# Attention kernel: the values product takes its PSUM bank from the shared ring of four, and z is rounded between the narrow exponentials

**Profiler page.** How to read it: one execution, slowest core, us unless ns; L and a number is a source line. 1 busy time by engine, 2 the same in 40 slices (tenths; PEclk the granted TensorE clock), 3 DMA queues, 4 the chain that set the end, 5 groups by cost and what they waited for, 6 DMA issues and landing times. The chain is left out here.

```text
span 1635.7 us, 24987 instructions
## 1 busy us (share of the span) xinstructions
PE 1359.8 (83%) x8579; PEld 1116.3 (68%) x8579; DVE 919.2 (56%) x2631; ACT 722.8 (44%) x1900; POOL 452.1 (28%) x568
## 2 busy tenths in 40 slices
PE   5889999999964099999999606889989899996785
PEld 4667777777754088899999605667777677774464
DVE  4777777777774001011101055777777777786877
ACT  4556566566641022222222204545555555554753
POOL 2633232232221600011121253522212212222442
PEclk9999999999985599999999857989999999998798
DMA  6520000000011234545554222000000000002000
GB/s 137 143 93 1 14 1 2 1 2 1 2 70 54 103 128 143 203 174 178 190 185 172 83 83 88 17 1 2 1 1 1 1 1 1 2 1 59 1 26 26
DMA packets 60660, 97.78 MB, mean 60 GB/s; under 512 B 27037, under 2 KB 50490, under 8 KB 54554
## 3 DMA queue, kind: packets, MB, share of 16 engines
q1 hardware_dynamic: 48634, 53.62, 10.7%
q0 software_dynamic: 8112, 41.91, 7.4%
q10 hardware_dynamic: 3792, 0.67, 0.3%
HBM read 83.86 MB, written 19.45 MB: 63 GB/s over the span
## 5 line engine op out<-in xcount | busy, mean ns | idle before, releaser
L647 POOL TENSOR_TENSOR att_probs<-att_probs,att_rsum 128x384 f32<-128x384 f32 x320 | 215.8, 700 | 653.2 <-DVE att_rsum L874 653.2
L732 ACT ACTIVATE att_probs<-att_s,att_negmax 128x256 f32<-128x256 f32 (+3 forms) x512 | 263.6, 527 | 147.9 <-DVE att_negmax L869 147.4
L1407 ACT ACTIVATE ex_a<-ex_h,g_small 128x256 f32<-128x256 f32 x184 | 87.3, 474 | 324.4 <-PE ex_h L1478 324.4
L1426 DVE TENSOR_SCALAR ex_t<-ex_t,g_small 128x256 f32<-128x256 f32 x46 | 22.9, 539 | 349.6 <-DMA g_small<-small_rows,g_owner 202.6
L1069 PE MATMUL att_ring<-ident,att_probs 128*128 128x128 f32 x1280 | 182.7, 283 | 36.9 <-DVE att_pT L893 24.9
L1478 PE MATMUL ex_h<-ex_t,g_w 128*128 128x256 f32 x736 | 209.1, 408 | 1.1 <-DVE ex_t L1426 1.1
L1069 PEld LDWEIGHTS att_ring<-ident,att_probs 128*128 128x128 f32 x1280 | 137.9, 142 | 84.7 <-DVE att_pT L893 32.7
L1478 PEld LDWEIGHTS ex_h<-ex_t,g_w 128*128 128x128 f32 x736 | 190.5, 331 | 6.4 <-DVE ex_t L1426 1.5
L1491 PE MATMUL ex_y<-g_w,ex_a 128*128 128x256 f32 x736 | 188.5, 379 | 0.0
L744 ACT ACTIVATE att_pT<-att_ring 128x512 f32<-128x512 f32 (+1 forms) x192 | 100.1, 556 | 132.4 <-PE att_ring L1069 132.4
L1086 PE MATMUL att_z<-att_pT,att_v 128*64 128x256 f32 (+1 forms) x1536 | 154.3, 350 | 0.0
(11 more groups left out here) (292 smaller groups left out, 2694.8 us busy)
## 6 DMA issues: line engine op xcount, KB each, us to landing
g_w<-in_L_ffn_fc_w SPq DMA_DIRECT2D x16, 1024.0 KB, 5.3
ex_rows<-sent_rows SPq DMA_DIRECT2D x23, 256.0 KB, 2.9
made_rows<-ex_y SPq DMA_DIRECT2D x23, 256.0 KB, 2.1
x_sb<-in_x SPq DMA_DIRECT2D x4, 512.0 KB, 6.0
out<-x_sb SPq DMA_DIRECT2D x4, 512.0 KB, 2.9
sent_rows<-in_x SPq DMA_DIRECT2D x1, 1792.0 KB, 22.4
c_rows<-in_ctx SPq DMA_DIRECT2D x3, 512.0 KB, 5.3
g_small<-small_rows SPq DMA_DIRECT2D x8, 134.0 KB, 5.3
```

Of the source, the lines that this page charges most:

```text
L647: pool.tensor_tensor(prob_tile(j, h), prob_tile(j, h), rsum[:, j, h:h + 1].to_broadcast([P, width[j]]), ALU.mult).then_inc(pool_norm_ready, 1)
L732: act.activation(prob_tile(j, h), s_ps[i % 2][:, h, 0:width[j]], ACT.Exp, bias=negmax[:, j, h:h + 1], accum_out=sums[:, j, h:h + 1], scale ...
L1407: act.activation(a_sb[:, n % RING, :], h_ps[n % 4][:, 0:BLOCK], ACT.Gelu_apprx_tanh, bias=g.b1(j, s)).then_inc(a_ready, 1)
```

**Old kernel.**

| what | before |
| --- | --- |
| time, median of 3 runs | 1637.39 us (1635.62 to 1637.81) |
| the profiled execution: time, span | 1637.59 us, 1635.7 us |
| busy: TensorE (PE), VectorE (DVE), ScalarE (ACT), GpSimd (POOL) | 83%, 56%, 44%, 28% |
| PE busy, 300 to 400 us (causal attention) | 97.55 of 100 us |
| PE busy, 1120 to 1220 us (banded attention) | 91.78 of 100 us |
| granted TensorE clock in these two stretches | 1.00 and 0.95 of full speed |

**Task.**

```python
q, k, v = u @ W_Q, ctx @ W_K, ctx @ W_V                     # u = layernorm(x); the first attention adds biases
scores = einsum('bqhe,bkhe->bhqk', q, k) / 8
scores = where(mask, scores, IGNORE)                        # causal in the first, |i - j| <= 128 in the second
pattern = softmax(scores, axis=-1)
z = einsum('bkhe,bhqk->bqhe', v, pattern)
x = x + einsum('bqhe,hed->bqd', z, W_O)                     # the first adds b_O
```

**Patch.**

`z_ps` is given up and the ring gets a fourth bank. The values product of pair `n - 1` becomes a job `Z` of the ring, in `queue()` just ahead of the turns of pair `n`; it waits for the job four places ahead of it, and the job four places behind it waits for `z_lo`. On ScalarE the copy `z_hi` moves from behind the exponentials of the last block (`i` = 3) to between those of `i` = 2 and `i` = 3. On VectorE `z_lo` moves from behind the last reciprocal (and, in the banded attention, the normalisation of the last block) to between the reciprocals of `i` = 2 and `i` = 3.

```diff
--- before.py
+++ after.py
@@ -469,12 +469,15 @@
                 jobs.append(("CT", b + 1, CT_AT.index(p)))
             if b + 1 < B and p in UT_AT:
                 jobs.append(("UT", b + 1, UT_AT.index(p)))
+            if n >= 1:
+                jobs.append(("Z", n - 1))
             jobs += [("T", n, q) for q in t_of[0] + t_of[1]]
-        return jobs + [("T", N - 1, q) for q in t_of[2] + t_of[3]] + [("O", n, a) for n in (N - 2, N - 1) for a in range(2)]
+        return jobs + [("T", N - 1, q) for q in t_of[2] + t_of[3]] + \
+            [("O", N - 2, 0), ("O", N - 2, 1), ("Z", N - 1), ("O", N - 1, 0), ("O", N - 1, 1)]
 
     ring_jobs = queue()
     turn_number = {job: k for k, job in enumerate(ring_jobs)}
-    RING = 3
+    RING = 4
 
     with ExitStack() as ctx:
         sb = lambda n, s, d: ctx.enter_context(nc.sbuf_tensor(f"{tag}_{n}", s, d))
@@ -498,7 +501,6 @@
         z_hi, z_lo = sb("z_hi", [P, S], F32R), sb("z_lo", [P, S], F32R)
         s_ps = [ctx.enter_context(nc.psum_tensor(f"{tag}_s{i}", [P, 2, BANK], F32)) for i in range(2)]
         ring = [ctx.enter_context(nc.psum_tensor(f"{tag}_ring{i}", [P, BANK], F32)) for i in range(RING)]
-        z_ps = ctx.enter_context(nc.psum_tensor(f"{tag}_z", [P, BANK], F32))
 
         const_step, const_ready = sem("const_step"), sem("const_ready")
         unit_loaded, bias_loaded = [sem(f"unit_loaded{i}") for i in range(len(units))], sem("bias_loaded")
@@ -541,7 +543,7 @@
             elif kind == "UT":
                 pe.wait_ge(ut_ready, 2 * n + ring_jobs[k][2] + 1)
             else:
-                pe.wait_ge({"Q": q_ready, "K": k_ready, "V": v_ready}[kind], n + 1)
+                pe.wait_ge({"Q": q_ready, "K": k_ready, "V": v_ready, "Z": z_ready}[kind], n + 1)
 
         def wait_unit(eng, kind, half):
             i = units.index((kind, half))
@@ -734,7 +736,7 @@
 
                 def z_of(n):
                     act.wait_ge(pv_done, n + 1)
-                    copy_hi(z_hi[:, :], z_ps[:, :], bias[:, 2, n % NP:n % NP + 1] if biased else None, z_hi_ready)
+                    copy_hi(z_hi[:, :], bank_of("Z", n)[:, :], bias[:, 2, n % NP:n % NP + 1] if biased else None, z_hi_ready)
 
                 def turn_of(n, q):
                     if q not in act_turns:
@@ -783,9 +785,9 @@
                     if b + 1 < B and p in UT_AT:
                         ut_of(b + 1, UT_AT.index(p))
                     exp_of(n, 2)
-                    exp_of(n, 3)
                     if n >= 1:
                         z_of(n - 1)
+                    exp_of(n, 3)
                     for q in t_of[0] + t_of[1]:
                         turn_of(n, q)
                 for q in t_of[2] + t_of[3]:
@@ -883,7 +885,7 @@
 
                 def z_of(n):
                     dve.wait_ge(z_hi_ready, n + 1)
-                    sub_hi(z_lo[:, :], z_ps[:, :], bias[:, 2, n % NP:n % NP + 1] if biased else None, z_hi[:, :], z_ready)
+                    sub_hi(z_lo[:, :], bank_of("Z", n)[:, :], bias[:, 2, n % NP:n % NP + 1] if biased else None, z_hi[:, :], z_ready)
 
                 def turn_of(n, q):
                     if q not in dve_turns:
@@ -953,11 +955,11 @@
                     max_of(n, 2)
                     max_of(n, 3)
                     rsum_of(n, 2)
+                    if n >= 1:
+                        z_of(n - 1)
                     rsum_of(n, 3)
                     if TPB - 1 in dve_norms:
                         norm_of(n, TPB - 1)
-                    if n >= 1:
-                        z_of(n - 1)
                     for q in t_of[0] + t_of[1]:
                         turn_of(n, q)
                     if p == 1 and b >= 1:
@@ -1083,7 +1085,7 @@
                     todo = both[:2] + [x for x in todo if len(x[1]) == 1] + both[2:]
                     for s, (t, js, h) in enumerate(todo):
                         c0, c1 = P * (js[0] % 2), P * (js[-1] % 2) + P
-                        last = pe.matmul(z_ps[DH * h:DH * h + DH, 2 * P * g + c0:2 * P * g + c1],
+                        last = pe.matmul(bank_of("Z", n)[DH * h:DH * h + DH, 2 * P * g + c0:2 * P * g + c1],
                                          v[:, t, DH * (head + h):DH * (head + h) + DH], pT[:, h, slots.index((g, t)), c0:c1],
                                          start=(opens and s < 2), stop=(s >= len(todo) - 2), skip_group_check=True)
                     return last
@@ -1095,7 +1097,7 @@
                     b, p = divmod(n, NP)
                     pe.wait_ge(v_ready, NP * b + TPB * (p // 4) + TPB)
 
-                    ge(pe, z_ready, n)
+                    wait_bank_free(pe, "Z", n)
                     values(n, place[0] // 2, True)
                     values(n, place[2] // 2, False).then_inc(pv_done, 1)
```

**Forecast.** The prediction took TensorE's in-order queue and the returns it waits for to set the time in both attentions. With 15 us banded and 5 us causal it forecast 1637 - 20 = 1617 us, range 1602 to 1634.

**Effect.** The kernel now needs 2.8% less time.

The changed kernel takes 1591.51 us (median of 4 runs, 1589.63 to 1591.93) beside 1636.51 us for the kernel before on the same chip: a ratio of 0.9721, 95% interval 0.9706 to 0.9735, so about 45 us less. The profiled execution took 1591.12 us with a span of 1589.2 us.

A forecast was written before the change was run, and what follows sets the result against it.

The forecast's parts named there:

- The direction and the place: Faster by over 0.2% (chance 0.82), mainly in the banded attention, where TensorE waited for VectorE's copies.
- the price of the wait that would be left: Banded attention, last turn of a pair: copy 0.4 us late, costing TensorE some 0.65 us, perhaps 0.3 us more at second projection.
- 15 us banded: Banded attention: about 0.5 us returned in each of 31 pairs, 15 us.
- 5 us causal: Causal attention: the turn waits for the earlier rounding of z instead of ScalarE's copies (7.6 us of waits), returning 5 us.
- The normalisation of the last block: Banded attention: it starts near 1234.15 instead of 1233.22 us and takes 1.16 us, so the copy ends about 0.4 us late.
- The 1.5 us per pair: Banded attention: TensorE's loss to VectorE's copies before turns and output projections, about 1.5 us for each of some 25 recorded pairs.
- The forecast mechanism: Causal attention: the turn concerned waits for the rounding of z, which comes earlier than ScalarE's copy; given 5 us.
- The rival that was named: Banded attention: if exponentials, normalisation and copy set the period, 0.4 us is added to 31 pairs: 1650 us; slower had chance 0.09.

**Why the prediction was right in kind and too small.**

The direction and the place were right: with four banks TensorE no longer stood before VectorE's copies in most pairs of the banded attention. With the ring change alone, and z rounded in its old place, the kernel took 1605.6 us, 31 of the 45 us that the whole change returned (1636.5 to 1591.5 us). **The main cause is therefore the fourth bank and the new order of reuse: the first projection takes a bank that is emptied earlier (with the ring alone it waited 9 times, 9.9 us, for VectorE's copies in the banded attention, before 25 times, 17.9 us), and TensorE's long idle stretches there, with the lower clock that went with them, go.** Which of the two, bank or order, carries it no run separates. The turns are freed by the moved rounding: they waited 26 times before, 27 times with the ring alone, 4 times with the rounding alone and 4 times with both.

**The step that failed is the price of the wait that would be left.** The prediction said that a copy 0.4 us late would still cost the last turn of each banded pair some 0.65 us, so that only 0.5 us of a lost 1.5 us came back. The copy came earlier, no such wait was left in a plain pair, and the lower clock behind the long waits was in no term. Three terms of the sum (15 us banded, nothing for the clock, 5 us causal) were mis-sized.

- **The normalisation of the last block was carried over with its old duration.** The prediction put it 0.9 us later and let it take 1.16 us again, so that the copy behind it would end 0.4 us late and the last turn would wait 0.65 us. It did start 0.86 us later, but took 0.62 us; counted from the values product, the copy started 0.29 us earlier than before and the turns waited for nothing. The 1.16 us were no property of the instruction: it had run while GpSimd normalised another block. With GpSimd kept busy again in the changed kernel it took 1.72 us, and the plain pair went from 12.70 to 13.75 us. So a plain pair gained 0.92 us (13.62 to 12.70) instead of 0.5 us. The profile before showed this: the same line took 0.62 us for the first block of a pair, when GpSimd stood idle, and 1.16 us for the last.

   The Trainium skill says in "SBUF — State Buffer", section "SBUF: two separate sides", that of VectorE in its two-port mode and GpSimd the one that starts first holds a shared pair of SBUF ports for its whole instruction, while the other blocks. The trace agrees in kind: with GpSimd kept busy the normalisation ended 0.14 us after GpSimd's second operation. In which mode this instruction ran no row shows.

   The 1.5 us per pair were also a mean over unlike pairs: a plain pair waited 0.6 us (0.41 and 0.20), a long one up to 4.45 us (2.05 and 2.40). Behind the first batch the seven long pairs returned 18.2 us, 2.6 us each, and the twenty others 16.9 us; all 31 returned 33.5 us where 15 us were forecast.

- **The clock was not in the sum.** In the long pairs, those with extra work for VectorE, TensorE stood idle for up to 2.4 us at a time, and the granted clock behind that was at its lower level, 1.2 GHz: matmuls of 256 columns started 0.21 us apart instead of 0.12. Filling these waits with idle transposes, and changing nothing else, made the kernel before 12.2 us faster (1624.15 us). Some 8.4 us of that lie behind the first batch, where seven falls of the clock are gone in the changed kernel; in the first batch it still falls. So about 8 of the 45 us are the banded attention's clock. The table of the profile before had the clock of 0.95 in the banded attention beside 1.00 in the causal one, and the prediction passed over it.

- **The causal attention was given 5 us and ended 9.1 us earlier** (last rounding at 465.2 instead of 474.3 us). The forecast mechanism did not show as a gain in the plain pairs: the new wait for `z_lo` made them longer, 12.80 to 13.10 us. The gain lies in the long pairs, 18.1 to 15.8 us and 14.5 to 13.5 us, where the projections' waits for VectorE's copies, which the prediction did not count, fell from 6.0 to 2.0 us and two of four falls of the clock went. It needs both halves of the change: with the ring alone this attention ended 3.3 us later than before, the turn then waiting for a late `z_lo` (16.6 us in 26 waits), and with the rounding moved alone 9.6 us later (15.6 us in 25 waits for ScalarE's copy). Each alone kept all four falls.

The rival that was named, that the loop through exponentials, normalisation and copy already set the banded period, has a true core: in the changed kernel that loop has next to no slack, as the run with GpSimd kept busy shows (1.05 us more per pair for 1.10 us more of normalisation). But the change shortened the loop, and a plain pair is then set by TensorE's own work: it was busy for 12.70 of 12.70 us.

The parts do not add: the ring alone gives 31 us, the rounding alone 6 us, both 45 us. In the causal attention they cost 3.3 and 9.6 us alone and return 9.1 us together. In the 31 banded pairs they return 29.3 and 11.8 us alone and 33.5 us together, about 8 us less than their sum. Either half alone ends most of the falls of the clock behind the first batch (none left with the ring, one with the rounding, of seven), so that a gain counted twice there is likely the clock's; this was not tested.

**What to carry to other kernels.**

When a ring of buffers grows or gets another job, write down for each job which engine empties the buffer it takes over, and when: the job that waits for the busiest engine should be given a bank that another engine has already emptied. Before an instruction's duration is carried into a new order, look at the same line in other places of the pair: if it has two durations, see which engine works beside the slow one, and whether it still will. Do not price a wait by its mean over unlike pairs: the few long ones can hold half of the gain. An idle stretch of TensorE is priced by the idle time and by the matmuls behind it, so compare their start-to-start times there with those elsewhere.

**What the runs showed of the hardware.**

- TensorE's clock was granted at its lower level (0.50 from 1160.0 to 1162.8 us) behind an idle stretch of 2.13 us in an otherwise busy stage, and twelve matmuls started 0.21 instead of 0.12 us apart. With 14 transposes in that wait, and 0.60 us of idle time left, they kept 0.12 us. The length of one idle stretch did not decide it alone: one of 1.70 us in the changed kernel (before 1144.6 us) left the clock at 1.00, and one of 1.65 us in the kernel before (before 1190.0 us), with another of 0.41 us just ahead of it, did not.
- VectorE's float32 `TENSOR_SCALAR` from SBUF to SBUF (two of 128x256) took 0.62 us with GpSimd idle, 1.16 us beside GpSimd's `TENSOR_TENSOR` and 1.72 us beside two of them in a row; GpSimd's own went from 0.83 us to 0.87 us at most (1.73 us for two). VectorE's copy out of PSUM took 0.54 to 0.55 us in all of these.
